# Query projections of two batches as three products of rounded parts

## Chip, cores and metric

The kernel runs on the 8 cores of one Trainium2 chip. Each core computes four of the 32 batches; the cores exchange nothing. The metric is the device time in microseconds of the slowest core.

## What is computed

A cross-attention layer with a residual and a layer norm: x and the context are 32 x 256 x 256, 16 heads of 16, and a boolean mask.

```python
qs = (q @ wq).reshape(Bq, Lq, H, HD).transpose(0, 2, 1, 3)     # q is x; k and v are the context
ks_ = (k @ wk).reshape(Bq, Lk, H, HD).transpose(0, 2, 1, 3)
vs = (v @ wv).reshape(Bq, Lk, H, HD).transpose(0, 2, 1, 3)
scores = jnp.einsum('bhqd,bhkd->bhqk', qs, ks_) / jnp.sqrt(jnp.float32(HD))
scores = jnp.where(mask[:, None, :, :], -jnp.inf, scores)
attn_w = jax.nn.softmax(scores, axis=-1)
attn = jnp.einsum('bhqk,bhkd->bhqd', attn_w, vs)
attn = attn.transpose(0, 2, 1, 3).reshape(Bq, Lq, H * HD)
out = attn @ wo + q
mu = jnp.mean(out, axis=-1, keepdims=True)
var = jnp.mean((out - mu) ** 2, axis=-1, keepdims=True)
return (out - mu) / jnp.sqrt(var + EPS) * gamma + beta
```

The mask is true for the first 192 to 256 keys of a batch, and where it is true the score becomes minus infinity. So at most the last 64 keys of a batch count; a test of the mask at the start takes the way with one block of 64 keys (`blocks == 1`).

## The kernel before

**Tiling.** A unit is one batch and one group of 8 heads: 4 batches x 2 groups = 8 units (UNITS). For each unit TensorE computes the scores once for their row maxima (`max_first`, line 785, operands of type fp32r), DVE reduces them (`own_max`, line 591), TensorE turns the maxima (`turn_max`, line 794), ACT copies them (`copy_max`, line 461), TensorE computes the scores again with mask and maximum added (`scores`, lines 808 to 814), ACT takes the exponential (`exps`, line 466), and TensorE weighs the values and sums the weights (`weigh`, line 868). ACT makes a first reciprocal of the sums (`guess_recip`) and DVE the quotients (`quotients`, lines 637 to 643).

**Order.** Every engine has its own program, written out by hand, in order; semaphores join them. In the loop over u, TensorE does scores(u), weigh(u-1), turn_max(u+1), one projection (`project_at(u)`), max_first(u+2). The projections in there: keys of the second pair of batches before the loop, queries of batch 2 at u = 1 and of batch 3 at u = 3 (Q_AT), values of the second pair at u = 2 (V_AT, line 753), output projections of batches 0 and 1 at u = 4 and 5 (OUT_AT, line 883). The queries of batches 0 and 1 are projected before the branch.

**The query projection.** `project_q(b)` (line 768) multiplies wq and the transposed x of a batch (xT), both fp32: 2 groups x 2 halves of the contraction, 128x128 weights, 256 columns. Its result stands in the one bank p_p, which ACT rounds into q_mask (`round_q`, line 440) and DVE copies into q_full (`copy_q`, line 578). The value projection of the second pair writes p_p too, and so waits for the q_full of batch 2 (line 748); the output projection of batch 0 waits for the q_full of batch 3.

**Around the change.** ACT, before the branch: q_full and mask_add of batch 0 (lines 472, 474), copy_max(0), round_q of batch 1, exps(0). ACT, after it: copies of the values and of the turned maxima, `beside(0)` (the keys' copy), then its loop, which begins with exps(1). DVE, before the branch: own_max(1) last. DVE, after it: the masking rows of batch 2 (`mask_rows`, line 583, two instructions), then its loop, which at u does own_max(u+1), take_projected(u-1) (the q_full of batch 2 at u = 2), quotients(u-1). GpSimd spreads the keys of a batch over heads (`spread`, line 294), pairs them (line 300) and makes the masks of batches 1 to 3 (line 323); from the first moments on it makes the reciprocal deviations and the last steps of the layer norm of batches 0 to 2 (lines 351 to 369).

**Transfers.** SyncE issues all loads up front, in this order: context of the first pair, wk, xT0, wq, m_in (two), m_look, xT1, four strips of masks, wv, context of the second pair, xT2, four strips, wo, xT3, x_in of all batches (line 248), gamma, beta. xT transfers have line 223.

Of the kernel before, what the change touches and what calls it, by code (L numbers as in the profile page):

```python
# [13 lines left out]
F32 = mybir.dt.float32  # L14
F32R = mybir.dt.float32r
# [4 lines left out]
ACT = mybir.ActivationFunctionType  # L20
# [15 lines left out]
def build(nc, x, x_t, ctx_t, mask_t, wq, wk, wv, wo, gamma, beta, out):  # L36
# [21 lines left out]
    with ctx:  # L58
        def sb(name, shape, dt=F32):
            return ctx.enter_context(nc.sbuf_tensor(name, shape, dt))  # L60
# [4 lines left out]
        def sem(name):  # L65
            return ctx.enter_context(nc.semaphore(name))
# [17 lines left out]

        x_in = [sb(f"x_in{b}", [P, QT, D]) for b in range(B)]
        xT = [sb(f"xT{b}", [P, DT, S]) for b in range(B)]
        cT = sb("cT", [P, GROUPS, PIECES, DT, PB * BK])
        m_look = sb("m_look", [P, (GROUPS - 1) * BK * B * S // P], U8)
        m_in = sb("m_in", [P, B, S], U8)
# [62 lines left out]
        s_k_proj, s_kT = sem("s_k_proj"), sem("s_kT")  # L152
        s_k_first, s_k_first_too, s_k_hi, s_k_pair, s_more = sem("s_k_first"), sem("s_k_first_too"), sem("s_k_hi"), sem("s_k_pair"), sem("s_more")
        s_q_proj = sem("s_q_proj")
        s_q_mask = [sem(f"s_q_mask{b}") for b in range(B)]
        s_q_full = [sem(f"s_q_full{b}") for b in range(B)]
        s_mask_rows = [sem(f"s_mask_rows{b}") for b in range(B)]
# [20 lines left out]
        def projected(blocks):  # L178
            return [(0, 0)] + [(n, p) for n in range(1, blocks) for p in range(PIECES)] + \
                [(0, p) for p in range(1, PIECES)]  # L180
# [222 lines left out]
        def _(act):  # L403
# [66 lines left out]
            round_q(0, [0])  # L470
            act.wait_ge(s_q_mask[0], 2)
            act.activation(q_full[:, 0, :, :], p_p[:, :].rearrange("p (g s) -> p g s", g=NG), ACT.Copy).then_inc(s_q_full[0], 1)
            act.wait_ge(s_strip_first, 64)
            act.activation(mask_add[:, 0, :, 0, :], m_strip[:, 0, :, 0, :], ACT.Copy, scale=-2 * BIG).then_inc(s_mask_add[0], 1)
            copy_max(0)
            round_q(1, [1])
            exps(0)

            def rest(blocks):

                def nth(u, kb):
                    return anew(blocks, 1) + u * blocks + kb

                def guess_recip(u):

                    act.wait_ge(s_weighed, (u + 1) * blocks)
                    if u >= 2:
                        act.wait_ge(s_rough, u - 1)
                    act.activation(guess[u % 2][:, :], weigh_bank(u)[:, 0:S], ACT.Ln).then_inc(s_log, 1)
                    act.wait_ge(s_log, u + 1)  # L490
                    act.activation(guess[u % 2][:, :], guess[u % 2][:, :], ACT.Exp, scale=-1.0).then_inc(s_guess, 1)  # L491

                def normalise(b):
                    act.wait_ge(s_shift, b + 1)
                    for t in range(QT):
                        act.activation(y[b][:, t, :], z_of(b, t), ACT.Identity, bias=shift[b][:, t:t + 1],  # L496
                                       scale=rstd[b][:, t:t + 1]).then_inc(s_normal, 1)

                def beside(u):

                    if u == K_AT:
                        copy_k(blocks, 0, 1)
                    if u in Q_AT:
                        round_q(Q_AT[u], range(2))
                    if u == V_AT:
                        copy_v(blocks, 0, 1)
                        mask_rows(3, range(2))

                if blocks == 1:
                    copy_v(blocks, 0, 0, [0])  # L510
                    copy_max(1)
                    copy_v(blocks, 0, 0, [1])
                    beside(0)
                    for u in range(1, UNITS):
                        if u >= 2:
                            act.wait_ge(s_weighed, u - 1)
                        exps(u)
                        guess_recip(u - 1)
                        if u + 1 < UNITS:
                            copy_max(u + 1)  # L520
                        beside(u)
                        if u in NORMAL_AT:
                            normalise(NORMAL_AT[u])
                    guess_recip(UNITS - 1)
                else:
                    copy_v(blocks, 0, 0)
                    for n, p in projected(blocks)[1:-1]:
                        copy_k(blocks, n, p)
                        copy_v(blocks, n, p)
                    for u in range(UNITS):  # L530
                        act.wait_ge(s_scores, nth(u, 0))
                        copy_max(u, 1)
                        for kb in range(blocks):
                            if u * blocks + kb >= 1:
                                act.wait_ge(s_weighed, u * blocks + kb)
                            exps(nth(u, kb))
                        guess_recip(u)
                        beside(u)
                        if u in NORMAL_AT:
                            normalise(NORMAL_AT[u])  # L540
                normalise(LAST - 1)
# [5 lines left out]
        def _(dve):  # L547
# [66 lines left out]
            def rest(blocks):  # L614
# [64 lines left out]
                        residual(OUT_AT[u])  # L679
                        moments_of(OUT_AT[u])  # L680

                for half in range(2):
                    mask_rows(2, half)
                if blocks == 1:
                    for u in range(1, UNITS):
                        if u + 1 < UNITS:
                            own_max(u + 1)
                        take_projected(u - 1)
                        if u == UNITS - 1:
                            residual(LAST - 1)  # L690
                            moments_of(LAST - 1)
                        quotients(u - 1)
                else:
                    for u in range(UNITS):
                        maxima(u)
                        take_projected(u - 1)
                        if u < UNITS - 1:
                            quotients(u)
                    residual(LAST - 1)
                    moments_of(LAST - 1)  # L700
# [11 lines left out]
        def _(pe):  # L712
# [43 lines left out]
            def project_q(b, blocks):  # L756

                if b == 1:
                    pe.wait_ge(s_q_full[0], 1)
                elif b == 2:  # L760
                    pe.wait_ge(s_kT, len(projected(blocks)))
                elif b == 3:
                    pe.wait_ge(s_v_copied, len(projected(blocks)))
                pe.wait_ge(s_wq, 16)
                pe.wait_ge(s_xT[b], 16)
                for g in range(NG):
                    for t in range(DT):
                        last = pe.matmul(p_p[:, g * S:(g + 1) * S], wq_sb[:, t, g * P:(g + 1) * P], xT[b][:, t, :],  # L768
                                         start=(t == 0), stop=(t == DT - 1))
                last.then_inc(s_q_proj, 1)  # L770

            def max_first(u):
# [240 lines left out]
```

## Time and profile before

| what | value |
|---|---|
| time before, median of 3 runs | 63.22 us (62.69 to 64.22) |
| the profiled execution | 62.83 us |
| its span, slowest core (core 1) | 61.0 us |
| spans of cores 0 to 7 | 60.8, 61.0, 60.4, 60.1, 59.6, 60.5, 60.1, 60.1 us |
| mean granted clock of TensorE, core 1 | 0.952 |
| busy on core 1: TensorE, DVE, ACT, GpSimd | 49.7, 38.2, 31.7, 31.7 us |
| chain that ended last: TensorE, GpSimd, DVE, ACT | 57%, 21%, 4%, 3% of the span |

The profile is one execution, seen on its slowest core. The span runs from the first to the last instruction; the time is measured around it and is 1.8 us more. Times in rows are microseconds from the start of the span, unless marked ns. A row of a timeline tells how long an instruction or a run of like instructions was busy; the number in brackets is how long the engine stood idle in front of it, and what ended that.

### The profile page before, as it was taken

What the parts mean: (1) busy time and instruction counts of PE and PEld (TensorE: products, weight loads), DVE (VectorE), ACT (ScalarE), POOL (GpSimd) and SP (SyncE); (2) the same over time, 40 slices, a digit from 0 to 9 for tenths busy, and PEclk for the clock granted to TensorE, in tenths of its full rate; (3) what the DMA queues carried; (4) which work ended last, traced back from release to release, by engine and by line L of the source; (5) the groups of instructions that cost most, each with busy time, mean ns of one, the idle gap of its engine ahead of it and who ended that gap; (6) DMA issues with size and microseconds to landing.
All of it is one profiled execution on the core that took longest, in us unless ns stands there. A gap on an engine that the chain in (4) does not pass through costs nothing.

```text
span 61.0 us, 1294 instructions; the slowest of 8 cores (59.6 to 61.0 us)
## 1 busy us (share of the span) xinstructions
PE 49.7 (81%) x445; PEld 36.0 (59%) x445; DVE 38.2 (63%) x80; ACT 31.7 (52%) x62; POOL 31.7 (52%) x46
## 2 busy tenths in 40 slices
PE   2999999599999999999999999999999189900000
PEld 2787985586967587567677686786565056400000
DVE  4890047986985268669069369969974649591400
ACT  5910060826765947889977903909902963510000
POOL 4200039999939989986000000081985498378600
PEclk9999999999999999999999999999999999995555
DMA  0796999997986993000000000000004001300072
GB/s 0 184 226 126 291 283 277 228 230 167 338 240 92 37 58 28 0 0 0 11 0 0 5 0 5 0 11 0 0 0 172 0 5 63 120 5 0 16 257 87
DMA packets 3978, 5.43 MB, mean 89 GB/s; under 512 B 768, under 2 KB 2048, under 8 KB 3968
## 3 DMA queue, kind: packets, MB, share of 16 engines
q1 hardware_dynamic: 3968, 5.31, 37.0%
q8 instruction: 5, 0.08, 0.6%
q14 instruction: 5, 0.04, 0.2%
HBM read 4.26 MB, written 1.05 MB: 87 GB/s over the span
## 4 chain that ended last, share of the span: by engine, by line
PE 57%; POOL 21%; issue 7%; DVE 4%; ACT 3%; ACTq 1%; POOLq 0%; DVEq 0%
PE p_p L768 12%; PE mx L719 10%; PE mx L785 7%; PE p_w L868 7%; POOL y L369 6%; POOL y L364 6%; PE sc L808 5%; POOL rstd L354 5%; PE mx L794 3%; ACT y L496 3%; PE p_p L883 3%; PE p_w L736 2%; PE sc L811 2%; POOL var_eps L352 2%; PE p_p L736 1%
## 5 line engine op out<-in xcount | busy, mean ns | idle before, releaser
L294 POOL TENSOR_TENSOR k_hi<-kT,head_rows 64x512 fp32r<-64x512 f32 x7 | 7.7, 1093 | 6.8 <-ACT kT L431 6.4
L591 DVE TENSOR_REDUCE neg_max<-mx 128x16 f32<-128x1024 f32 x8 | 9.8, 1223 | 2.0 <-PE mx L785 2.0
L466 ACT ACTIVATE probs<-sc 128x1024 f32<-128x1024 f32 x8 | 8.2, 1021 | 4.0 <-PE sc L814 3.9
L768 PE MATMUL p_p<-xT,wq_sb 128*128 128x256 f32 x32 | 7.7, 382 | 0.0
L719 PE MATMUL mx<-neg_max 128*128 128x256 f32 x16 | 6.5, 581 | 1.2 <-DVE neg_max L548 1.2
L637 DVE TENSOR_TENSOR miss<-p_w,guess 128x256 f32<-128x256 f32 x7 | 3.0, 425 | 7.1 <-ACT guess L491 7.0
L785 PE MATMUL mx<-k_hi,q_mask 128*128 128x256 f32 x32 | 6.2, 314 | 0.8 <-DVE q_mask L574 0.8
L351 POOL TENSOR_SCALAR neg_mean<-moments 128x2 f32<-128x2 f32 x3 | 0.8, 262 | 11.3 <-DVE moments L660 11.1
L768 PEld LDWEIGHTS p_p<-xT,wq_sb 128*128 128x128 f32 x32 | 5.8, 190 | 0.8
L496 ACT ACTIVATE y<-z,shift,rstd 128x256 f32<-128x256 f32 x6 | 3.3, 593 | 5.6 <-POOL shift L358 5.6
L785 PEld LDWEIGHTS mx<-k_hi,q_mask 128*128 128x128 f32 x32 | 4.5, 188 | 2.2 <-DVE q_mask L574 1.2
L364 POOL TENSOR_TENSOR y<-y,gamma_sb 128x512 f32<-128x512 f32 x3 | 3.8, 1267 | 3.9 <-ACT y L496 3.9
L719 PEld LDWEIGHTS mx<-neg_max 128*128 128x128 f32 x16 | 4.6, 297 | 2.1 <-DVE neg_max L548 1.2
L808 PE MATMUL sc<-q_full,k_pair 32*128 32x256 f32 x64 | 5.7, 426 | 0.0
L323 POOL TENSOR_SCALAR mask_add<-m_strip 128x512 bf16<-128x512 uint8 x3 | 4.7, 1555 | 1.2 <-POOL k_pair L300 1.0
L440 ACT ACTIVATE q_mask<-p_p 64x512 fp32r<-64x512 f32 x6 | 3.5, 591 | 2.9 <-PE p_p L768 2.9
L868 PE MATMUL p_w<-probs,ones_pair 128*32 128x256 f32 x56 | 4.5, 391 | 0.0
L643 DVE SCALAR_TENSOR_TENSOR attn<-miss,rough 128x256 f32<-128x256 f32 (+1 forms) x9 | 4.3, 483 | 0.3
L868 PE MATMUL p_w<-probs,v_pair 128*32 128x256 f32 x56 | 4.3, 379 | 0.0
L461 ACT ACTIVATE max_rows<-mx 128x256 fp32r<-128x256 f32 x8 | 3.0, 370 | 2.2 <-PE mx L794 2.2
L369 POOL TENSOR_TENSOR y<-y,beta_sb 128x512 f32<-128x512 f32 x3 | 3.8, 1269 | 0.2
L883 PE MATMUL p_p<-wo_sb,attn 128*128 128x256 f32 x16 | 3.8, 379 | 0.0
(95 smaller groups left out, 93.1 us busy)
## 6 DMA issues: line engine op xcount, KB each, us to landing
xT<-x_t SPq DMA_DIRECT2D x4, 256.0 KB, 5.6
x_in<-x SPq DMA_DIRECT2D x4, 256.0 KB, 7.5
out<-y SPq DMA_DIRECT2D x3, 256.0 KB, 2.1
cT<-ctx_t SPq DMA_DIRECT2D x2, 128.0 KB, 3.4
wk_sb<-wk SPq DMA_DIRECT2D x1, 256.0 KB, 2.7
wq_sb<-wq SPq DMA_DIRECT2D x1, 256.0 KB, 5.5
wv_sb<-wv SPq DMA_DIRECT2D x1, 256.0 KB, 4.7
wo_sb<-wo SPq DMA_DIRECT2D x1, 256.0 KB, 4.3
```

The lines of the kernel that those rows point to most:

```text
L294: return pool.tensor_tensor(to, keys[r, :, b % PB, :].unsqueeze(2).to_broadcast([r.stop - r.start, NG, HH, BK]), head_rows[r, :].unsqueeze ...
L364: pool.tensor_tensor(y[b][:, :, :], y[b][:, :, :], gamma_sb[:, :].unsqueeze(1).to_broadcast([P, QT, D]), ALU.mult).then_inc(s_scaled, 1)
L369: pool.tensor_tensor(y[b][:, :, :], y[b][:, :, :], beta_sb[:, :].unsqueeze(1).to_broadcast([P, QT, D]), ALU.add).then_inc(s_y_early, 1)
L466: act.activation(probs[n % 2][:, :, :], sc[:, :, 0:S], ACT.Exp, scale=SCALE).then_inc(s_exp, 1)
L496: act.activation(y[b][:, t, :], z_of(b, t), ACT.Identity, bias=shift[b][:, t:t + 1], scale=rstd[b][:, t:t + 1]).then_inc(s_normal, 1)
L591: dve.tensor_reduce(neg_max[n % 2][:, :, :, 0], mx[:, :, :].rearrange("p t (h c) -> p t h c", c=BK), AX.X, ALU.max, negate=True).then_inc( ...
L719: pe.matmul(mx[:, 1, 0:2 * P], neg_max[0][:, 0, :, :], neg_max[0][:, :, :, :], start=True, stop=True)
L768: last = pe.matmul(p_p[:, g * S:(g + 1) * S], wq_sb[:, t, g * P:(g + 1) * P], xT[b][:, t, :], start=(t == 0), stop=(t == DT - 1))
L785: last = pe.matmul(mx[:, t, half * HH * BK:(half + 1) * HH * BK], q_mask[half][:, b, g, t * P:(t + 1) * P], k_hi[half][:, b % 2, g, :, :], ...
L808: pe.matmul(sc[:, c, 0:S], k_pair[r, kb, b, g, :, :], q_full[r, b, g, :], start=True, stop=False)
L868: last = pe.matmul(weigh_bank(u)[c * PQ:(c + 1) * PQ, n * S:(n + 1) * S], v_pair[:, kb, b, g * PG + c, :] if n else ones_pair[:, :], weigh ...
L883: last = pe.matmul(p_p[:, t * D:(t + 1) * D], attn[b][:, g, t * P:(t + 1) * P], wo_sb[:, g, :], start=(g == 0), stop=(g == NG - 1))
```

## The change

Batches 2 and 3 get their queries from three products in place of one: the rounded wq with the rounded x, the remainder of wq with the rounded x, and the rounded wq with the remainder of x. All four operands have the type fp32r. The term of both remainders is left out. The rounded parts (wq_hi, x_hi) are made on ACT by a copy, the remainders (wq_lo, x_lo) on DVE by a subtraction. Batches 0 and 1 are projected as before.

On ACT the rounding of wq and of x of batch 2 stand between the mask of batch 0 and copy_max(0); the rounding of x of batch 3 stands between beside(0) and the loop. On DVE the remainders of x of batch 2 and of wq stand after the branch, where the masking rows of batch 2 stood; the masking rows and the remainder of x of batch 3 stand in the loop at u = 1, between own_max(2) and quotients(0). TensorE waits for the remainders ahead of the two projections.

```diff
@@ -84,6 +84,8 @@
 
         x_in = [sb(f"x_in{b}", [P, QT, D]) for b in range(B)]
         xT = [sb(f"xT{b}", [P, DT, S]) for b in range(B)]
+        wq_hi, wq_lo = (sb(f"wq_{s}", [P, DT, D], F32R) for s in ("hi", "lo"))
+        x_hi, x_lo = ([sb(f"x_{s}{b}", [P, DT, S], F32R) for b in range(B - 2)] for s in ("hi", "lo"))
         cT = sb("cT", [P, GROUPS, PIECES, DT, PB * BK])
         m_look = sb("m_look", [P, (GROUPS - 1) * BK * B * S // P], U8)
         m_in = sb("m_in", [P, B, S], U8)
@@ -152,6 +154,7 @@
         s_k_proj, s_kT = sem("s_k_proj"), sem("s_kT")
         s_k_first, s_k_first_too, s_k_hi, s_k_pair, s_more = sem("s_k_first"), sem("s_k_first_too"), sem("s_k_hi"), sem("s_k_pair"), sem("s_more")
         s_q_proj = sem("s_q_proj")
+        s_wq_hi, s_wq_lo, s_x_hi, s_x_lo = sem("s_wq_hi"), sem("s_wq_lo"), sem("s_x_hi"), sem("s_x_lo")
         s_q_mask = [sem(f"s_q_mask{b}") for b in range(B)]
         s_q_full = [sem(f"s_q_full{b}") for b in range(B)]
         s_mask_rows = [sem(f"s_mask_rows{b}") for b in range(B)]
@@ -470,8 +473,16 @@
             round_q(0, [0])
             act.wait_ge(s_q_mask[0], 2)
             act.activation(q_full[:, 0, :, :], p_p[:, :].rearrange("p (g s) -> p g s", g=NG), ACT.Copy).then_inc(s_q_full[0], 1)
+            act.wait_ge(s_wq, 16)
             act.wait_ge(s_strip_first, 64)
             act.activation(mask_add[:, 0, :, 0, :], m_strip[:, 0, :, 0, :], ACT.Copy, scale=-2 * BIG).then_inc(s_mask_add[0], 1)
+            act.activation(wq_hi[:, :, :], wq_sb[:, :, :], ACT.Copy).then_inc(s_wq_hi, 1)
+
+            def round_x(b):
+                act.wait_ge(s_xT[b], 16)
+                act.activation(x_hi[b - 2][:, :, :], xT[b][:, :, :], ACT.Copy).then_inc(s_x_hi, 1)
+
+            round_x(2)
             copy_max(0)
             round_q(1, [1])
             exps(0)
@@ -511,6 +522,7 @@
                     copy_max(1)
                     copy_v(blocks, 0, 0, [1])
                     beside(0)
+                    round_x(3)
                     for u in range(1, UNITS):
                         if u >= 2:
                             act.wait_ge(s_weighed, u - 1)
@@ -524,6 +536,7 @@
                     guess_recip(UNITS - 1)
                 else:
                     copy_v(blocks, 0, 0)
+                    round_x(3)
                     for n, p in projected(blocks)[1:-1]:
                         copy_k(blocks, n, p)
                         copy_v(blocks, n, p)
@@ -679,12 +692,26 @@
                         residual(OUT_AT[u])
                         moments_of(OUT_AT[u])
 
-                for half in range(2):
-                    mask_rows(2, half)
+                def rest_x(b):
+                    dve.wait_ge(s_x_hi, b - 1)
+                    dve.tensor_tensor(x_lo[b - 2][:, :, :], xT[b][:, :, :], x_hi[b - 2][:, :, :].bitcast(F32),
+                                      ALU.subtract).then_inc(s_x_lo, 1)
+
+                rest_x(2)
+                dve.wait_ge(s_wq_hi, 1)
+                dve.tensor_tensor(wq_lo[:, :, :], wq_sb[:, :, :], wq_hi[:, :, :].bitcast(F32), ALU.subtract).then_inc(s_wq_lo, 1)
+                if blocks > 1:
+                    for half in range(2):
+                        mask_rows(2, half)
+                    rest_x(3)
                 if blocks == 1:
                     for u in range(1, UNITS):
                         if u + 1 < UNITS:
                             own_max(u + 1)
+                        if u == 1:
+                            for half in range(2):
+                                mask_rows(2, half)
+                            rest_x(3)
                         take_projected(u - 1)
                         if u == UNITS - 1:
                             residual(LAST - 1)
@@ -763,10 +790,16 @@
                     pe.wait_ge(s_v_copied, len(projected(blocks)))
                 pe.wait_ge(s_wq, 16)
                 pe.wait_ge(s_xT[b], 16)
+                terms = [(wq_sb, xT[b])]
+                if b >= 2:
+                    pe.wait_ge(s_wq_lo, 1)
+                    pe.wait_ge(s_x_lo, b - 1)
+                    terms = [(wq_hi, x_hi[b - 2]), (wq_lo, x_hi[b - 2]), (wq_hi, x_lo[b - 2])]
                 for g in range(NG):
-                    for t in range(DT):
-                        last = pe.matmul(p_p[:, g * S:(g + 1) * S], wq_sb[:, t, g * P:(g + 1) * P], xT[b][:, t, :],
-                                         start=(t == 0), stop=(t == DT - 1))
+                    for n, (w, xs) in enumerate(terms):
+                        for t in range(DT):
+                            last = pe.matmul(p_p[:, g * S:(g + 1) * S], w[:, t, g * P:(g + 1) * P], xs[:, t, :],
+                                             start=(n == 0 and t == 0), stop=(n == len(terms) - 1 and t == DT - 1))
                 last.then_inc(s_q_proj, 1)
 
             def max_first(u):
```

## Rows read from the trace of the kernel before

**Rows 1.** Busy time by stretch: busy us and instructions per engine, granted clock, transfers.
```profile
20.00:38.00 18.00, 18.00 (x208) 12.82 (x208) 11.50 (x20) 13.20 (x27) 7.91 (x8) 1.00 0.19 12
```

**Rows 2.** Chain that ended last, in order of time: start us, us, what.
```profile
21.31 1.73 PE p_p L768 x8
23.03 0.47 PE mx L785 x4
...
25.86 0.86 PE p_p L753 x4
...
29.80 1.73 PE p_p L768 x8
...
34.37 1.73 PE p_p L883 x8
...
36.61 0.04 DVE neg_max L591
...
37.75 0.69 DVE z L649
...
39.59 0.22 POOL neg_mean L351
```

**Rows 3.** Timeline of ACT: start us, us, instruction, idle before it.
```profile
11.30 0.60 ACT L472 ACTIVATE q_full<-p_p 128x512 f32<-128x512 f32 x1
11.92 0.63 ACT L474 ACTIVATE mask_add<-m_strip 128x512 bf16<-128x512 uint8 x1
14.31 0.38 ACT L461 ACTIVATE max_rows<-mx 128x256 fp32r<-128x256 f32 x1 [1.76 <-PE mx L794]
...
19.98 1.02 ACT L466 ACTIVATE probs<-sc 128x1024 f32<-128x1024 f32 x1 [0.82 <-PE sc L814]
...
30.87 0.36 ACT L461 ACTIVATE max_rows<-mx 128x256 fp32r<-128x256 f32 x1
```

**Rows 4.** Issue and time to landing of xT2: core 1, then core 5.
```profile
7.67 0.43 SPq L223 DMA_DIRECT2D xT<-x_t  x1
xT<-x_t SPq DMA_DIRECT2D x1, 256.0 KB, 5.3
xT<-x_t SPq DMA_DIRECT2D x1, 256.0 KB, 6.1
```

**Rows 5.** Timeline of DVE.
```profile
8.40 0.68 DVE L597 TENSOR_TENSOR k_hi<-kT,head_rows 64x512 fp32r<-64x512 f32 x1 [3.78 <-ACT kT L431]
9.01 1.26 DVE L583 TENSOR_SCALAR q_mask<-m_in 64x512 fp32r<-64x512 uint8 x1
...
17.22 0.88 DVE L583 TENSOR_SCALAR q_mask<-m_in 64x512 fp32r<-64x512 uint8 x2
18.99 1.23 DVE L591 TENSOR_REDUCE neg_max<-mx 128x16 f32<-128x1024 f32 x1 [0.90 <-PE mx L785]
21.87 0.42 DVE L637 TENSOR_TENSOR miss<-p_w,guess 128x256 f32<-128x256 f32 x1 [1.65 <-ACT guess L491]
...
22.66 0.69 DVE L643 SCALAR_TENSOR_TENSOR attn<-miss,rough 128x256 f32<-128x256 f32 x1
23.54 1.23 DVE L591 TENSOR_REDUCE neg_max<-mx 128x16 f32<-128x1024 f32 x1 [0.19 <-PE mx L785]
24.68 0.68 DVE L578 COPY q_full<-p_p 128x512 f32<-128x512 f32 x1
...
26.42 0.42 DVE L637 TENSOR_TENSOR miss<-p_w,guess 128x256 f32<-128x256 f32 x1 [1.05 <-ACT guess L491]
```

**Rows 6.** Timeline of GpSimd.
```profile
8.54 1.44 POOL L294 TENSOR_TENSOR k_hi<-kT,head_rows 64x512 fp32r<-64x512 f32 x1 [6.41 <-ACT kT L431]
...
19.55 2.13 POOL L294 TENSOR_TENSOR k_hi<-kT,head_rows 64x512 fp32r<-64x512 f32 x2
21.76 0.61 POOL L300 TENSOR_TENSOR k_pair<-kT,pair_rows 128x256 f32<-128x256 f32 x1
22.46 1.50 POOL L323 TENSOR_SCALAR mask_add<-m_strip 128x512 bf16<-128x512 uint8 x1
```

## The prediction

> **What bounds the kernel now.** I read the stretches first. From 20 to 38 us TensorE is busy in all of the 18.00 us, with the granted clock at 1.00 [rows 1]: here only TensorE's instruction stream, or something that stops it, moves the time. Then I read the chain of work that ended last, in order of time [rows 2]. It runs along TensorE until the maxima of unit 6 at 36.6 us, goes over a DVE reduction to the residual of batch 0 at 37.75, and from 39.59 lies on GpSimd, which takes batch 0, 1 and 2 in order to the end. So a time that TensorE gains or loses before 36.6 moves the start of that last part, and with it the end, one for one. Both changed projections lie on this chain, at 21.31 and 29.80 [rows 2]. Last I read the timelines of ACT, DVE and GpSimd around the places where work is added [rows 3, 5, 6], and the landing of the transfers that it needs [rows 4].
>
> **What the change removes from TensorE.** A projection is now 4 matmuls of plain fp32, recorded as 8, in 1.73 us: 0.216 us each [rows 2]. It becomes 12 matmuls on fp32r operands, in 128x256 tiles. The nearest row is the maxima, 4 such matmuls, in 0.47 us: 0.118 each [rows 2]. 12 x 0.118 = 1.41 us, a gain of 1.73 - 1.41 = 0.32 per projection, 0.64 for both. Bounds: half of the plain rate, 12 x 0.108 = 1.30, gives 0.43 each and 0.86 for both; no gain at all would need 0.144 each, which the 0.47 excludes for a stream whose operands are ready. I take 0.32.
>
> The Trainium skill (TensorE: Matmul & The Clock Gate, Back-to-back issue gap) puts a warm isolated gap at N/2.4 + 2.5 ns, which for 256 columns is 109 ns; the row here shows 118. By the page the sum would be 0.42 per projection, by the row 0.32.
>
> **What it adds to ACT, first place.** Rounding wq and x of batch 2 are two 128x512 activations; the nearest row is the query copy of that size, 0.60 us [rows 3]. They stand behind the mask that ends at 11.92 + 0.63 = 12.55, and in front of the copy of the maxima at 14.31, before which ACT now idles 1.76 us [rows 3]. The first ends at 13.17. The second waits for xT2, issued at 7.67 and landed 5.3 later, 12.97 [rows 4]; it ends at 13.17 + 0.62 = 13.79, 0.5 us before 14.31. Cost: nothing. The cover is thin: queued behind it are the copy of the maxima, the rounding of batch 1's queries and the first exponential, and the DVE copy of batch 1's queries waits for that rounding. On core 5 xT2 took 6.1 [rows 4], so the rounding ends at 7.67 + 6.1 + 0.62 = 14.39, 0.1 us behind what core 1 needs; a landing 1 us later would cost about 1 us. ACT waits for wq too, but TensorE used wq before.
>
> **ACT, second place.** Rounding x of batch 3 stands in front of the second exponential, before which ACT idles 0.82 us [rows 3]; 0.60 fits, and xT3 is long there. Cost: nothing, 0.2 us of cover left. Without cover, each 0.1 us would go to the exponential and the weighing behind it.
>
> **What it adds to DVE, first place.** Behind the maxima of unit 1, two masking instructions (0.88 us, from 17.22) go, and the remainders of x2 and of wq come, 128x512 subtractions with both inputs in SBUF. The nearest rows are the 64x512 product, 0.68, and the 128x512 residual, 0.69 [rows 5, 2]. 17.22 + 0.70 + 0.70 = 18.62, and the maxima of unit 2 start at 18.99 [rows 5]. Up to 0.37 us is free; the projection that needs them comes at 21.31. Cost: nothing.
>
> **DVE, second place.** This is where I expect the gain to go. Behind the maxima of unit 2 (18.99 + 1.23 = 20.22) now come the two masking instructions and the remainder of x3; behind them wait the quotients of unit 0, at 21.87 today, the maxima of unit 3 at 23.54 and the query copy of batch 2 at 24.68 [rows 5]. Alone the three need 0.46 + 0.46 + 0.70 = 1.62 us and end at 21.84: free by 0.03 us. But GpSimd works there without a gap, two products from 19.55 to 21.68 and a pair product from 21.76 [rows 6], and this trace shows such a pair of engines blocking each other. The mask at 9.01 took 1.26 instead of the 0.44 of the pair at 17.22, while GpSimd's product of 8.54 ended at 9.98, and that product took 1.44 instead of the 1.07 of the pair at 19.55, beside DVE's product at 8.40 [rows 5, 6]. So each held the other up until nearly its end. The quotient's last step at 22.66 took 0.69, beside GpSimd's mask from 22.46; the step of the same size at 26.42 took 0.42 [rows 5].
>
> The two ends: if DVE's three go through together once GpSimd's first product ends at 20.6, they end near 22.1, and since TensorE's maxima are what DVE waits for next, nothing is late. If each of the three waits out one GpSimd instruction, and GpSimd's are pushed back in turn, I get: mask 20.5 to 20.9, second product to 21.8, mask to 22.15, pair product to 22.6, remainder 22.5 to 23.15. The quotients then start at 23.17 in place of 21.87 and take 1.1 to 1.2 (today 1.48, of which 0.27 was such a wait), so the maxima of unit 3 start at 24.3 in place of 23.54, and the query copy ends 1.82 later at 26.12 (1.82 is today's distance from 23.54 to 24.68 + 0.68). If DVE does not get in between GpSimd's two products either, 0.6 us more.
>
> Who waits: the value projection of the second pair, at 25.86, needs that query copy because it writes the same bank [rows 2]. Today the copy ends at 25.36, 0.5 us early. With the projection 0.32 us shorter TensorE would be there at 25.54. With the copy at 26.12 plus 0.05 it starts at 26.17: 0.31 later than today. So the first shortening is gone and 0.31 is lost. Later DVE has 1 us of idle time before the quotients of unit 1 and catches up.
>
> I take the middle case, each of the three waiting out one instruction, since the trace shows the waiting engine served when the other's instruction ends, both ways.
>
> The Trainium skill (SBUF — State Buffer, Who interferes with whom) says that a DVE instruction with two SBUF inputs, or in a two-port mode, and a GpSimd instruction exclude each other for the whole instruction. The 1.26 us mask agrees. The 0.69 us step does not: it ended at 23.35 while GpSimd's mask ran to 23.96. By the page every one of the three blocks fully, which is the dearer of the ends above.
>
> **Second shortening.** At 29.80 the remainder of x3 is long there. Next in line are the copy of the maxima on ACT, 30.87 + 0.36 = 31.23, wanted at 31.53 and now at 31.21, which just holds, and the output projection at 34.37 [rows 2, 3]. 0.32 gained, at least 0.28.
>
> **Sum.** +0.31 (query copy late) - 0.32 = 0.0 us on the profiled execution, 62.83 us, whose span is 61.0. That execution is 0.4 below the median of the runs, 63.22. I forecast 63.0, between the two.
>
> **Rivals.**
> (A) The gain arrives whole: DVE and GpSimd hardly collide, 0.64 (0.86 at the bound) off: 62.83 - 0.64 = 62.2. For it: alone the three fit by 0.03 us. Against: GpSimd is busy all through. Chance 0.3.
> (B) The forecast, gain and stall cancel: 62.6 to 63.2. Chance 0.4.
> (C) Slower: DVE is shut out until GpSimd's second product is over, at 21.68, so the query copy comes 0.6 later, at about 26.7; TensorE starts the value projection at 26.77, 0.91 late, less 0.32: +0.6, 63.4 (63.8 from the median). It turns to a loss once the maxima of unit 3 start later than about 24.3. For it: the product at 8.54 held DVE until its end. Chance 0.2.
> (D) ACT stands at the transfer of x2: xT2 later than 13.68 on the slowest core pushes everything behind 14.31. It is a loss beyond 0.64 us of lateness: 1 us late gives 62.83 - 0.64 + 1.0 = 63.2, 2 us 64.2. Landings of 12.97 and 13.77 speak against more than 0.1. Chance 0.05.
> (E) The change does not do what it says: the fp32r stream runs at the plain rate of 0.216, 12 x 0.216 = 2.59, 0.86 more for each projection, +1.7: 64.5. The maxima's 0.118 speaks against it. Chance 0.05.
>
> **Numbers.** Range 62.0 to 63.8: from the whole gain at its bound (62.83 - 0.86 = 61.97) to C on the median's scale. About 2% (1.3 us) is what a measurement of this kernel can tell from no change. The largest gain in the sum, 0.86, is below that, so faster by over 2% needs slower runs of the kernel before as well: 0.07. Slower by over 2% needs E, or D together with C: 0.07. Within 2%: 0.86.
>
> **What would show it.** Step 1: the spacing of the projection's matmuls, 12 in about 1.41 us. ACT: the copy of the maxima still at about 14.3, and the idle before the second exponential at about 0.2. DVE: the masks and the x3 remainder behind 20.2, their durations (0.42, 0.42, 0.68 alone) and the start of the quotients (21.9 in A, 23.2 in B, 23.8 in C). TensorE: a wait in front of the value projection, on the query copy of batch 2. If that wait is missing and the projection is 1.4 us, A is right; if the projection takes over 1.73, E is.

## Result: 0.8% slower, and the profile after

| | median | ratio to before (95% interval) |
|---|---|---|
| before | 62.69 us (20 runs) | |
| changed | 63.25 us (20 runs) | 1.0084 (1.0054 to 1.0113) |

The medians are of all 20 runs; the ratio leaves out the runs in which the cores of a die showed a lower clock and a longer span. The loss is 0.0084 x 62.7 = 0.53 us: small, but the interval excludes no change. The forecast was no change in the sum, and 63.0 us. The time lies in the range. That 63.25 stands so near to 63.0 is luck: 63.0 was set between the profiled execution, 62.83, and a median of three runs, 63.22, and 20 runs put the kernel before at 62.69.

The profiled execution of the changed kernel has a span of 61.3 us on its slowest core, core 7. When data arrive differs from core to core, so I compare distances from one event: the start of the maxima of unit 2, at 18.22 on core 1 before and at 18.13 on core 7 now. A time of core 7 plus 0.09 is thus the same place on core 1. First the busy time by stretch, to be held against [rows 1]:

```profile
20.00:38.00 18.00, 17.02 (x204) 12.53 (x196) 13.42 (x22) 12.71 (x26) 8.93 (x8) 1.00 0.17 12
```

TensorE is no longer busy all through: 0.98 us of idle time. The next view, TensorE's timeline of core 7, shows where it lies (start, busy, instruction, idle before it):

```profile
18.13 0.74 PE L818 MATMUL mx<-k_hi,q_mask 128*128 128x256 f32 x4
...
20.97 0.48 PE L801 MATMUL p_p<-x_hi,wq_hi 128*128 128x256 f32 x2
21.29 0.40 PE L801 MATMUL p_p<-x_hi,wq_lo 128*128 128x256 f32 x2
21.53 0.40 PE L801 MATMUL p_p<-x_lo,wq_hi 128*128 128x256 f32 x2
...
25.58 0.41 PE L827 MATMUL mx<-ident,neg_max 128*128 128x128 f32 x2 [0.48 <-DVE neg_max L604]
26.18 1.10 PE L780 MATMUL p_p<-wv_sb,cT 128*128 128x256 f32 x4 [0.19 <-DVE q_full L591]
...
31.84 0.74 PE L818 MATMUL mx<-k_hi,q_mask 128*128 128x256 f32 x4 [0.31 <-ACT max_rows L464]
```

After the first pair the rounded matmuls follow each other in 0.24 us per pair, 0.12 each. Three waits are new, with 0.48, 0.19 and 0.31 us. The same places in the kernel before, TensorE's timeline of core 1 and then ACT's copy of the values:

```profile
18.22 0.74 PE L785 MATMUL mx<-k_hi,q_mask 128*128 128x256 f32 x4
...
25.69 1.03 PE L753 MATMUL p_p<-wv_sb,cT 128*128 128x256 f32 x4
26.71 0.74 PE L785 MATMUL mx<-k_hi,q_mask 128*128 128x256 f32 x4
...
31.28 0.73 PE L785 MATMUL mx<-k_hi,q_mask 128*128 128x256 f32 x4
```

```profile
26.76 1.12 ACT L448 ACTIVATE v_pair<-p_p 64x128 f32<-64x128 f32 x4
```

The first two waits of the changed kernel are DVE's. The next two views, its timeline and GpSimd's on core 7, answer to [rows 5, 6]:

```profile
18.90 1.23 DVE L604 TENSOR_REDUCE neg_max<-mx 128x16 f32<-128x1024 f32 x1 [0.61 <-PE mx L818]
20.16 2.09 DVE L596 TENSOR_SCALAR q_mask<-m_in 64x512 fp32r<-64x512 uint8 x2
22.17 0.68 DVE L697 TENSOR_TENSOR x_lo<-xT,x_hi 128x512 fp32r<-128x512 f32 x1
22.78 0.41 DVE L650 TENSOR_TENSOR miss<-p_w,guess 128x256 f32<-128x256 f32 x1
...
24.22 1.21 DVE L604 TENSOR_REDUCE neg_max<-mx 128x16 f32<-128x1024 f32 x1
25.36 0.67 DVE L591 COPY q_full<-p_p 128x512 f32<-128x512 f32 x1
```

```profile
19.75 2.22 POOL L297 TENSOR_TENSOR k_hi<-kT,head_rows 64x512 fp32r<-64x512 f32 x2
22.05 1.28 POOL L303 TENSOR_TENSOR k_pair<-kT,pair_rows 128x256 f32<-128x256 f32 x1
```

The two masks took 2.09 us in place of 0.88, and the query copy ends at 26.03. GpSimd's pair product took 1.28 in place of 0.61, beside the second mask and the remainder. The remainder itself was not held up (0.68). The third wait is ACT's. Its timeline shows the chain from the value copies to the maxima's copy, in one run of work without idle time:

```profile
27.32 1.12 ACT L451 ACTIVATE v_pair<-p_p 64x128 f32<-64x128 f32 x4 [0.90 <-PE p_p L780]
28.46 1.28 ACT L423 ACTIVATE q_mask<-m_in 64x512 fp32r<-64x512 uint8 x2
29.77 1.03 ACT L469 ACTIVATE probs<-sc 128x1024 f32<-128x1024 f32 x1
...
31.43 0.37 ACT L464 ACTIVATE max_rows<-mx 128x256 fp32r<-128x256 f32 x1
```

All eight cores, in us behind their own start of the maxima of unit 2 (from the timelines; the end is the end of the last instruction of DVE or GpSimd):

| | quotients 0 | value projection | maxima 5 | end |
|---|---|---|---|---|
| before, all cores | 3.65 | 7.47 | 13.06 | 39.25 |
| changed, cores 1, 2, 5, 6, 7 | 4.65 | 8.05 | 13.72 | 39.91 |
| changed, cores 0, 3, 4 | 4.16 | 7.57 | 13.23 | 39.42 |

The collision has two outcomes, a costly one with the pair of masks at 2.09 us and a cheap one with 1.60. Which one comes goes with what happens 2.5 us earlier, where DVE makes the remainders of x of batch 2 and of wq and GpSimd the mask of batch 1 (`mask_add`). DVE's row and GpSimd's, of core 7, then of core 3:

```profile
17.01 0.68 DVE L697 TENSOR_TENSOR x_lo<-xT,x_hi 128x512 fp32r<-128x512 f32 x1
17.71 1.96 POOL L326 TENSOR_SCALAR mask_add<-m_strip 128x512 bf16<-128x512 uint8 x1 [0.97 <-POOL k_pair L303]
```

```profile
16.62 1.05 DVE L697 TENSOR_TENSOR x_lo<-xT,x_hi 128x512 fp32r<-128x512 f32 x1
16.51 1.52 POOL L326 TENSOR_SCALAR mask_add<-m_strip 128x512 bf16<-128x512 uint8 x1 [0.97 <-POOL k_pair L303]
```

On core 7 GpSimd's mask starts as DVE's remainder ends, and ends at 19.67, 1.54 behind the maxima of unit 2; GpSimd's key products then begin at 1.62, and each of DVE's masks runs into one. The other four costly cores show the same. On the three cheap cores GpSimd's mask starts earlier and ends at 0.94 or before, its key products begin at 1.08, and DVE's first mask passes in 0.42 us. So it is on all 40 cores of the five profiled runs that have the masks at this place beside GpSimd.

The whole difference is made before the maxima of unit 5; from there to the end both kernels take 26.19 us.

### The profile page after: what moved, and what is told of

The parts are those of the page before. It is cut to its first block, busy times and chain, and to the rows that moved or that the text cites. A ratio compares the mean times of both kernels' runs of the same rounds, so it can differ in the third digit from the quotient of the medians.

```text
span 61.3 us, 1319 instructions; the slowest of 8 cores (60.0 to 61.3 us)
## 1 busy us (share of the span) xinstructions
PE 49.3 (80%) x453; PEld 35.8 (58%) x453; DVE 41.2 (67%) x83; ACT 33.4 (54%) x65; POOL 32.8 (54%) x46
## 3 DMA queue, kind: packets, MB, share of 16 engines
HBM read 4.26 MB, written 1.05 MB: 87 GB/s over the span
## 4 chain that ended last, share of the span: by engine, by line
PE 42%; POOL 21%; DVE 13%; issue 10%; ACT 6%; ACTq 1%; POOLq 0%; DVEq 0%
PE mx L746 10%; PE mx L818 6%; POOL y L367 6%; POOL y L372 6%; PE p_p L801 6%; POOL rstd L357 5%; DVE q_mask L596 3%; PE p_w L901 3%; PE sc L841 3%; ACT y L507 3%; PE p_p L916 3%; DVE neg_max L604 2%; PE p_w L763 2%; PE p_p L780 2%; ACT probs L469 2%
## 5 line engine op out<-in xcount | busy, mean ns | idle before, releaser
L801 PE MATMUL p_p<-xT,wq_sb 128*128 128x256 f32 x16 | 3.9, 386 | 0.0
L827 PE MATMUL mx<-ident,neg_max 128*128 128x128 f32 x16 | 3.4, 293 | 0.6 <-DVE neg_max L604 0.5
L827 PEld LDWEIGHTS mx<-ident,neg_max 128*128 128x128 f32 x16 | 1.7, 140 | 3.4 <-issue 3.3
```

The costliest lines, as they stand in the source:

```text
L801: last = pe.matmul(p_p[:, g * S:(g + 1) * S], w[:, t, g * P:(g + 1) * P], xs[:, t, :], start=(n == 0 and t == 0), stop=(n == len(terms) - ...
```

## Experiments

**Theories.** DVE: beside GpSimd DVE is late, and eats the first shortening. ACT: its chain ahead of the maxima of unit 5 eats the second. Transfer: on some cores the rounding of x of batch 2 waits for its transfer, and the copy of the first maxima behind it. Rival to all: the rounded matmuls or the amount of added work cost the time. In the table at the end of this section "spans" is the mean span over all cores and compared runs, less that of the kernel before, run beside it; for the changed kernel that is not known.

**Is it DVE's work?** `no_remainders` takes DVE's work away, and with it the parts of the product that the remainders carry: it multiplies the rounded parts three times. `side_work_only` leaves the work and takes its use away:

```diff
--- after.py
+++ no_remainders.py
-                rest_x(2)
-                dve.wait_ge(s_wq_hi, 1)
-                dve.tensor_tensor(wq_lo[:, :, :], wq_sb[:, :, :], wq_hi[:, :, :].bitcast(F32), ALU.subtract).then_inc(s_wq_lo, 1)
...
+                for half in range(2):
+                    mask_rows(2, half)
...
-                    terms = [(wq_hi, x_hi[b - 2]), (wq_lo, x_hi[b - 2]), (wq_hi, x_lo[b - 2])]
+                    terms = [(wq_hi, x_hi[b - 2]), (wq_hi, x_hi[b - 2]), (wq_hi, x_hi[b - 2])]
```

> The changed kernel without its remainders: ACT's roundings and the 12 rounded matmuls per projection stay, DVE makes no remainder and its masking rows of batch 2 are back where they were before. The parts of the product that the remainders carry are left out (the rounded parts are multiplied three times). Theory, DVE: the loss comes from DVE's place beside GpSimd. Then the first shortening (0.3 us) arrives, the second is still held by the copy of the maxima of unit 5 on ACT, and the time is 0.35 us below the kernel before: ratio 0.994 (0.991 to 0.997). Rival, TensorE or ACT: the loss comes from the rounded matmuls, the roundings on ACT or their transfer. Then the ratio stays at about 1.008.

Measured: 1.0002 (0.9974 to 1.0031). Better than 1.008, but not the 0.994 that was expected. Behind the maxima of unit 2 the trace has just what the theory said: value projection 7.18, maxima 5 at 12.78, end 38.97, 0.28 less than before. So 0.3 us was missing in front of that event, which led to the theory of the transfer.

```diff
--- after.py
+++ side_work_only.py
                 terms = [(wq_sb, xT[b])]
-                if b >= 2:
-                    pe.wait_ge(s_wq_lo, 1)
-                    pe.wait_ge(s_x_lo, b - 1)
-                    terms = [(wq_hi, x_hi[b - 2]), (wq_lo, x_hi[b - 2]), (wq_hi, x_lo[b - 2])]
```

> The changed kernel with the plain fp32 projection for all batches: the rounded parts and the remainders are made in the same places, but nothing uses them. Theory, DVE: the query copy of batch 2 comes just as late, the value projection starts at about 26.2 as in the changed kernel, and the whole loss is there without any shortening: ratio 1.008 (1.005 to 1.011). Rival, the loss is in the rounded matmuls: ratio 1.000 (0.998 to 1.003).

Measured: 1.0123 (1.0070 to 1.0176, six runs): plain projections, and the loss is there. Its slowest core:

```profile
20.26 2.09 DVE L596 TENSOR_SCALAR q_mask<-m_in 64x512 fp32r<-64x512 uint8 x2
...
26.28 1.10 PE L780 MATMUL p_p<-wv_sb,cT 128*128 128x256 f32 x4 [0.19 <-DVE q_full L591]
```

On this core the value projection is 8.05 behind the maxima of unit 2, as on five cores of the changed kernel; on the other seven it is 7.57, the cheaper outcome, and their end only 0.15 later than before. So by this trace DVE's part is the smaller one of the 0.64 by which the mean span is longer; the rest lies in front of the maxima of unit 2, where the copy of the first maxima was up to 1.29 us late (below, under The transfer). In the changed kernel the value projection started at the same two distances with its shorter query projection: that bought nothing, and TensorE only waited longer. With both runs the rounded matmuls are cleared.

**Collision or amount of work?** GpSimd is held back until DVE is through:

```diff
--- after.py
+++ gpsimd_later.py
                 for b in range(PB, B):
+                    if blocks == 1 and b == PB:
+                        pool.wait_ge(s_x_lo, 2)
                     spread_hi(b, blocks)
```

> The changed kernel, but GpSimd waits for the remainder of x of batch 3 ahead of its key products of batch 2, so that DVE's two masks and the remainder run alone. Theory, collision: the two masks take 0.9 us in place of 2.1, the quotients of unit 0 start at about 22 in place of 22.8, the value projection follows without a wait, the second shortening is still held by ACT: ratio 0.994 (0.990 to 0.998). Rival, amount of work: DVE has too much to do there with or without GpSimd, the quotients stay at 22.6 or later and the ratio at 1.005 to 1.010.

Measured: 1.0052 (1.0022 to 1.0083). DVE and TensorE on core 1:

```profile
19.95 0.88 DVE L598 TENSOR_SCALAR q_mask<-m_in 64x512 fp32r<-64x512 uint8 x2
20.75 0.68 DVE L699 TENSOR_TENSOR x_lo<-xT,x_hi 128x512 fp32r<-128x512 f32 x1
21.57 0.42 DVE L652 TENSOR_TENSOR miss<-p_w,guess 128x256 f32<-128x256 f32 x1
...
25.09 1.03 PE L782 MATMUL p_p<-wv_sb,cT 128*128 128x256 f32 x4
```

The mechanism is as the theory has it: masks 0.88, quotients at 3.66, no wait ahead of the value projection (7.18), all with the same amount of work. It is the collision. The time is not as expected (0.990 to 0.998): GpSimd, which ends the kernel, now stands 0.45 us ahead of its second gamma product. The chain of work that ended last on core 1:

```profile
47.39 0.04 POOLq L366
47.43 0.45 issue
47.88 1.27 POOL y L367
```

Before, and in the changed kernel, this issue gap is 0.09. The end is at 39.31, though the moments of batch 0 are 0.3 us earlier than before. Why one more wait in GpSimd's program costs 0.36 us 20 us later was not tried.

**How much of it is the remainder?** The remainder of batch 3 leaves the crowded place, the masks stay:

```diff
--- after.py
+++ x3_late.py
                         if u == 1:
                             for half in range(2):
                                 mask_rows(2, half)
-                            rest_x(3)
                         take_projected(u - 1)
+                        if u == 2:
+                            rest_x(3)
```

> The changed kernel, but DVE makes the remainder of x of batch 3 one iteration later, behind the query copy of batch 2. The masks of batch 2 stay beside GpSimd. Theory, collision: two masks alone cost about 2.1 us there, the quotients of unit 0 start 0.6 earlier than in the changed kernel, the value projection has no wait, or a short one; the second shortening is still lost: 0.4 to 0.6 us below the changed kernel, ratio 1.001 (0.998 to 1.004). Rival, the masks' collision alone is enough to stop TensorE: ratio 1.006 or more.

Measured: 1.0035 (1.0005 to 1.0065). On five cores the value projection is on time (7.18, end 38.97). On cores 1, 3 and 7 the two masks alone take 2.09 us once more, the quotients start at 4.05, the value projection at 7.45 (end 39.30). In the costly outcome of the changed kernel the value projection is 0.87 behind its free place (8.05 against 7.18). The masks' collision alone makes 0.27 of that, the remainder behind them the other 0.60; in the cheap outcome (7.57) all 0.39 are the remainder's.

**ACT's chain.** The masks of batch 3 go to DVE, behind the maxima of unit 4, and the same move is made to the kernel before as a control:

```diff
--- after.py
+++ mask3_dve.py
                     if u == V_AT:
                         copy_v(blocks, 0, 1)
-                        mask_rows(3, range(2))
+                        if blocks > 1:
+                            mask_rows(3, range(2))
...
                             own_max(u + 1)
+                        if u == 3:
+                            for half in range(2):
+                                mask_rows(3, half)
```

> The changed kernel, but the masking rows of batch 3 are made by DVE behind the maxima of unit 4, where it idles, and not by ACT ahead of the fourth exponential. Theory, ACT holds the second shortening: ACT's chain is 0.8 us earlier there, the wait ahead of the maxima of unit 5 (0.3 us and its restart) goes, and the ratio falls by 0.5 us, from 1.008 to about 1.000 (0.997 to 1.003). Rival, the first wait alone makes the loss and the second gain is lost further on: the ratio stays at 1.006 to 1.010.

Measured: 1.0008 (0.9976 to 1.0041), the expected half us. Core 4, one of five with the cheap outcome:

```profile
28.58 1.02 ACT L469 ACTIVATE probs<-sc 128x1024 f32<-128x1024 f32 x1 [0.40 <-PE sc L851]
...
30.87 0.40 PE L805 MATMUL p_p<-x_lo,wq_hi 128*128 128x256 f32 x2
31.11 0.64 PE L822 MATMUL mx<-k_hi,q_mask 128*128 128x256 f32 x4
```

ACT now idles ahead of the exponential, and the maxima follow the projection without a wait. On the three cores with the value projection at 8.05, maxima 5 come at 13.25 in place of 13.72 and the end at 39.33 in place of 39.91.

> The kernel before, with both masks of batch 3 made by DVE behind the maxima of unit 4 and not by ACT: a control for what this move alone is worth. Theory: TensorE has no wait there before, so ACT being earlier is worth nothing, or the 0.05 us by which ACT is just in time: ratio 1.000 (0.998 to 1.002). Rival: the move alone makes the kernel faster, 0.997 or below, and explains part of what mask3_dve and spread_out gained.

Measured: 1.0029 (0.9998 to 1.0059): the move alone gains nothing. It only pays where something else made TensorE's part shorter.

**The transfer.** The kernel before, with ACT's roundings alone:

```diff
--- before.py
+++ act_only.py
+            act.wait_ge(s_wq, 16)
             act.wait_ge(s_strip_first, 64)
...
+            act.activation(wq_hi[:, :, :], wq_sb[:, :, :], ACT.Copy).then_inc(s_wq_hi, 1)
...
+            round_x(2)
             copy_max(0)
...
                     beside(0)
+                    round_x(3)
```

> The kernel before with ACT's three roundings in the places of the changed kernel, and nothing that uses them (plain projections, no remainders, masking rows where they were). Theory, transfer: on some cores the copy of the first maxima stands behind the rounding of x of batch 2, which waits for its transfer (up to 0.9 us in the traces so far); what follows the maxima of unit 2 keeps its spacing, and the time rises by 0.1 to 0.4 us: ratio 1.004 (1.001 to 1.007). Rival, the early part is free: ratio 1.000 (0.998 to 1.002), so the missing gain of the run without remainders lies elsewhere.

Measured: 1.0054 (1.0021 to 1.0087); distances behind the maxima of unit 2 are those of before. ACT on core 4, the slowest:

```profile
12.11 0.61 ACT L479 ACTIVATE wq_hi<-wq_sb 128x512 fp32r<-128x512 f32 x1
14.64 0.63 ACT L483 ACTIVATE x_hi<-xT 128x512 fp32r<-128x512 f32 x1 [1.92 <-DMA xT<-x_t]
15.18 0.37 ACT L464 ACTIVATE max_rows<-mx 128x256 fp32r<-128x256 f32 x1
```

And the transfer of xT2 on that core, with its time to landing:

```profile
xT<-x_t SPq DMA_DIRECT2D x1, 256.0 KB, 6.8
```

The transfer took 6.8 us here, and the copy came 1.26 us after TensorE had turned the maxima, in place of the 0.04 that all cores of the kernel before show. The same kernel with `round_x(2)` behind `exps(0)`:

> The kernel before with ACT's three roundings, as in the run act_only, but x of batch 2 is rounded behind the first exponential. Theory, transfer: the copy of the first maxima no longer stands behind a rounding that waits for its transfer on any core, and the 0.5% of act_only go: ratio 1.000 (0.997 to 1.002). Rival, the roundings cost ACT time whatever their place, or the loss is in the spread of the runs: ratio 1.004 or above.

Measured: 1.0011 (0.9975 to 1.0046); no core's copy is behind. The two intervals overlap a little, so the times alone do not part them; the copies in the traces do. And the run without remainders, with the same move:

> The run no_remainders (the parts of the product that the remainders carry are left out, DVE as before), with x of batch 2 rounded behind the first exponential. Theory: with the wait for the transfer gone, the first shortening (0.28 us in the trace of no_remainders) shows in the time, the second is still held by ACT: ratio 0.995 (0.992 to 0.998). Rival, the early part is no cause: the ratio stays at 1.000.

Measured: 0.9970 (0.9939 to 1.0000), in the expected band, and in the spans the 0.28 us that its trace promises. The changed kernel with this move alone:

> The changed kernel, but ACT rounds x of batch 2 behind the first exponential and not ahead of the copy of the first maxima. Theory, transfer: no core waits there any more, DVE's part and ACT's second part stay as they are: 0.2 us below the changed kernel, ratio 1.005 (1.002 to 1.008). Rival, the early part is free: ratio stays at 1.008.

Measured: 1.0079 (1.0042 to 1.0116). No core's copy is behind here either, but the interval holds both the expected 1.005 and the 1.008 of the rival: inconclusive. In the profile of the changed kernel the copy was behind on cores 0 and 3 alone, by 0.55 and 0.87 us, and neither was the slowest. So that this place costs time in the changed kernel is not shown; in act_only the trace shows it.

**All three.** The move of `round_x(2)`, one mask of batch 2 on each side of the maxima of unit 2, the masks of batch 3 on DVE, and the remainder of x of batch 3 beside them:

```diff
--- after.py
+++ spread_out.py
-            round_x(2)
             copy_max(0)
             round_q(1, [1])
             exps(0)
+            round_x(2)
...
+                else:
+                    mask_rows(2, 0)
...
                         if u == 1:
-                            for half in range(2):
-                                mask_rows(2, half)
+                            mask_rows(2, 1)
+                        if u == 3:
                             rest_x(3)
+                            for half in range(2):
+                                mask_rows(3, half)
```

> The changed kernel with all three causes taken away at once: x of batch 2 is rounded behind the first exponential; DVE makes one mask of batch 2 ahead of the maxima of unit 2 and one behind them; the remainder of x of batch 3 and both masks of batch 3 are made by DVE behind the maxima of unit 4. Theory: both shortenings (0.3 us each) arrive, no core waits for the transfer: 0.6 us below the kernel before, ratio 0.990 (0.987 to 0.994). Rival: another wait takes their place and the ratio stays at 0.996 or above.

Measured: 0.9956 (0.9927 to 0.9984), end at 38.88: half of what was expected of the trace and of the time. The remainder of batch 3 ended so late that the second projection started 0.25 us late. So it was moved to u = 2:

> As spread_out, but the remainder of x of batch 3 is made one iteration earlier, behind the query copy of batch 2: in spread_out the second projection started 0.2 us late, since that remainder ended only then. Theory: the value projection stays without a wait, the second projection starts in the stream, and the part behind the maxima of unit 2 is 0.55 to 0.65 us shorter than before (0.37 in spread_out): ratio 0.991 (0.988 to 0.995). Rival: DVE beside GpSimd is late once more, or the maxima wait for ACT, and the ratio stays at 0.995 or above.

Measured: 0.9949 (0.9914 to 0.9985), at the slow end of the expected 0.988 to 0.995, where the rival begins. On six of eight cores the end is at 38.64, 0.61 less than before, as expected; two have 38.9. Slowest core, 2:

```profile
25.30 0.68 DVE L698 TENSOR_TENSOR x_lo<-xT,x_hi 128x512 fp32r<-128x512 f32 x1
...
25.71 1.03 PE L786 MATMUL p_p<-wv_sb,cT 128*128 128x256 f32 x4
...
29.57 0.48 PE L807 MATMUL p_p<-x_hi,wq_hi 128*128 128x256 f32 x2
...
31.09 0.64 PE L824 MATMUL mx<-k_hi,q_mask 128*128 128x256 f32 x4
```

There is no wait left ahead of the value projection, the second projection or the maxima of unit 5. The time gives back 0.32 us (0.0051 x 62.6), the mean span 0.51. The mean end over the eight cores is 0.55 less than before, so the mean span is explained. That the slowest core gives back 0.2 us less stays open; cores differ by 1.3 us in when the maxima of unit 2 start in this trace (17.24 to 18.53). It is the lowest ratio, with an interval below the kernel before, but spread_out's 0.9956 cannot be told from it.

| run | ratio | spans, us | end behind maxima 2 |
|---|---|---|---|
| changed | 1.0084 | - | 39.42 or 39.91 |
| side_work_only | 1.0123 | +0.64 | 39.40, one 39.90 |
| x2_round_later | 1.0079 | +0.46 | 39.41 or 39.90 |
| act_only | 1.0054 | +0.30 | 39.25 |
| gpsimd_later | 1.0052 | +0.33 | 39.31 |
| x3_late | 1.0035 | +0.15 | 38.97 or 39.30 |
| before_mask3 | 1.0029 | +0.07 | 39.23 |
| act_only_late | 1.0011 | +0.02 | 39.24 |
| mask3_dve | 1.0008 | 0.00 | 38.83 or 39.33 |
| no_remainders | 1.0002 | -0.15 | 38.97 |
| no_rem_x2_late | 0.9970 | -0.28 | 38.95 |
| spread_out | 0.9956 | -0.39 | 38.88 |
| spread_out_2 | 0.9949 | -0.51 | 38.64 or 38.9 |

## Why the prediction was wrong

- **TensorE's shortening: right in kind, a little less in size.** 0.118 us per matmul was expected and 0.12 measured; the stream behind the first projection is 0.29 us earlier (value projection 7.18 in no_remainders, 7.47 before), expected 0.32.
- **DVE beside GpSimd: right in kind, and right in its end by luck.** The quotients were expected at 23.17, and 4.65 behind the maxima of unit 2 is 22.87 on core 1's clock, since the remainder of x of batch 3 did not wait for GpSimd (0.68). But the quotients then took 1.44 in place of the expected 1.1 to 1.2, so the two misses cancel: maxima of unit 3 expected at 24.3, found 6.09 behind, at 24.31; query copy expected to end at 26.12, found at 26.12 (7.90 behind). That the collision and not the amount of work does it, gpsimd_later shows. What was not foreseen is the cheaper outcome on three cores, and that "Cost: nothing" does not hold for DVE's first place: on core 7 GpSimd's mask took 1.96 us beside DVE's remainders, where core 1 before has 1.67 (from 17.79), and the key products began 1.62 behind the maxima of unit 2 in place of 1.33 (19.55 in [rows 6]).
- **The step that failed first: "it starts at 26.17: 0.31 later than today".** 25.86 is where the chain of work hands over to the value projection, after the turned maxima end. Its first matmul starts at 25.69, inside their tail. Against 25.69 a start at 26.17 is 0.48 late, and the found one (26.27, 0.15 behind the query copy and not 0.05) 0.58. After the stop TensorE also took 1.10 us for these four matmuls where it took 1.03. So the value projection ends 0.65 late (9.15 against 8.50), 0.34 more than forecast.
- **The step that failed second: "31.23, wanted at 31.53 and now at 31.21, which just holds".** 31.53 is the hand-over once more; and ACT's copy was taken to stay at 31.23. But its chain begins with the copies of the values, which wait for the value projection. From the end of that projection to the end of the maxima's copy it takes 4.51 us in every kernel with this order on ACT (8.50 to 13.01 before, 9.15 to 13.67 changed, 8.21 to 12.72 in no_remainders), and the maxima of unit 5 start 0.05 later in each. In the kernel before they start at 31.28, again 0.05 behind the copy's 31.23, and before_mask3 shows that TensorE's own stream was level with it: with the copy 0.63 us earlier the scores of unit 5 come only 0.02 earlier. ACT had no time in hand. So with this order these maxima move with the end of the value projection, and of the second shortening nothing could arrive. mask3_dve shows it: that chain 0.9 us shorter, and the half us comes.
- **Together**, at the end of the value projection +0.65 where +0.31 was forecast, and 0.0 for the second shortening where -0.32 was forecast: +0.65 for 0.0 on five cores, +0.17 on three.
- **Rival C's size, not its way.** C forecast +0.6, with the quotients at 23.8. They were at 22.87; the loss came by the two steps above.
- **Rival D was rated too low.** "Landings of 12.97 and 13.77 speak against more than 0.1" rested on two cores of one execution. In act_only a landing took 6.8 us, and the kernel lost 0.5% by ACT's roundings alone. But D is not the way of this loss: on the slowest core of the changed kernel the copy was on time.

The prediction's first reading, "TensorE is busy in all of the 18.00 us", hid one more thing. TensorE already waited for ACT there, without a gap in its rows: the row of the value projection runs to 26.72, beyond the start of the maxima of unit 4. In the chain of core 1 these maxima take 0.73 us, where those of unit 3 take 0.47 [rows 2]. The chain's row, then ACT's:

```profile
26.72 0.73 PE mx L785 x4
```

```profile
26.29 0.37 ACT L461 ACTIVATE max_rows<-mx 128x256 fp32r<-128x256 f32 x1
```

They start at 26.71, 0.05 behind the end of ACT's copy of the maxima of unit 3, for which the program makes TensorE wait there. side_work_only confirms it: with a value projection that ends 0.17 late, these maxima and the scores behind them start when they did before (8.49 and 9.16). Of the 0.65 us of the costly outcome only 0.39 reached TensorE's next scores (9.55 against 9.16); the whole 0.65 went to the maxima of unit 5 by way of ACT.

The Trainium skill (SBUF — State Buffer, Who interferes with whom) says that issue order decides which of the two engines is blocked. The two pairs of rows of core 7 and core 3 agree with that: where DVE's remainder came first it took 0.68 us and GpSimd's mask 1.96; where GpSimd's mask came first, at 16.51 against 16.62, it took 1.52 and the remainder 1.05.

## What to carry to other kernels

Measure a stall by the starts and ends of the instructions in the timeline, before and after, not against the hand-over in the chain of work: in a full TensorE stream the two differ by 0.17 us here, half of the gain that was at stake. Before shortening the engine that sets the time, ask of each semaphore that it takes how early it was, and on what its giver's chain hangs; here one was not early at all, though no row showed a wait, so the second half of the gain was gone before anything was added. And side work belongs where its engine idles and its neighbour on SBUF does too, and never ahead of a critical copy if it waits for a transfer of its own.

## Not expected of the hardware

The collision of DVE and GpSimd is not smooth: with the same instructions the pair of masks took 1.60 or 2.09 us and nothing between, and each core of the changed kernel ended in one of two spacings (39.42 or 39.91). And one more wait in GpSimd's program moved an issue gap 20 us further on from 0.09 to 0.45 us, on all eight cores.
